# Attention on TensorE: the key projection of the second next unit stands between scores and outputs, in place of behind the transposes

### What is the reference?

```python
def _L0_xattn_ref(q, k, v, Wq, bq, Wk, bk, Wv, bv, Wo, bo):
    qh = (q @ Wq.T + bq).reshape(B, Nq, H, D).transpose(0, 2, 1, 3)
    kh = (k @ Wk.T + bk).reshape(B, Nkv, H, D).transpose(0, 2, 1, 3)
    vh = (v @ Wv.T + bv).reshape(B, Nkv, H, D).transpose(0, 2, 1, 3)
    scale = D ** (-0.5)
    attn = jax.nn.softmax(jnp.einsum('bhqd,bhkd->bhqk', qh, kh) * scale, axis=-1)
    out = jnp.einsum('bhqk,bhkd->bhqd', attn, vh)
    out = out.transpose(0, 2, 1, 3).reshape(B, Nq, C)
    return out @ Wo.T + bo

x = x + _L0_xattn_ref(_layernorm(x, axis=-1), ctx_1024, ctx_1024, ...)
...
```

### What does the change do?

In the step of unit U, `project_keys(U + 2)`, with the wait for the context in front of it, is issued behind the scores of U and ahead of the outputs of U-2. The value projection stays where it was. The other engines' programs are the same.

```diff
                     score(U, b, j)
+                    if not (last and b == BT - 1):
+                        if n % 2 == 0:
+                            pe.wait_ge(ctx_split, t * 4 + (b + 2))
+                        project_keys(U + 2, (b + 1) % 2, j)
                     if not (first and n < 2):
                         pe.wait_ge(probs, U)
                         outputs(U - 2, *UNITS[n - 2], t * 8 + n // 2 * 2)
...
                     if not (first and n == 0):
                         transpose_probs(U - 1, *UNITS[n - 1], t if n == 2 and not first else None)
                     if not (last and b == BT - 1):
-                        if n % 2 == 0:
-                            pe.wait_ge(ctx_split, t * 4 + (b + 2))
-                        project_keys(U + 2, (b + 1) % 2, j)
                         project_values(U + 2, (b + 1) % 2, j)
```

### What does the profiler show before the change?

How to read it: one execution, slowest core, us unless ns; L and a number is a source line. 1 busy time by engine, 2 the same in 40 slices (tenths; PEclk the granted TensorE clock), 3 DMA queues, 4 the chain that set the end, 5 groups by cost and what they waited for, 6 DMA issues and landing times.

```text
span 1182.7 us, 27576 instructions
## 1 busy us (share of the span) xinstructions
PE 951.8 (80%) x9101; PEld 718.7 (61%) x9102; DVE 711.4 (60%) x1444; ACT 556.1 (47%) x1186; POOL 718.4 (61%) x1025
## 2 busy tenths in 40 slices
PE   4656999999999999985587969656417999999994
PEld 3334677777777777763244636343305888888883
DVE  5423677777777777763849396862373663633343
ACT  0322566666666666652246463615104545454541
POOL 8389766666666666670226261664869999700495
PEclk9887899999999999997797989877657999999997
DMA  8000011111111111520000000210244555321325
GB/s 287 0 19 19 28 40 40 36 45 36 37 43 36 37 43 36 171 61 1 0 1 0 1 1 1 72 36 1 72 151 145 171 154 143 109 67 44 107 75 165
DMA packets 61194, 74.79 MB, mean 63 GB/s; under 512 B 4192, under 2 KB 54496, under 8 KB 60896
## 3 DMA queue, kind: packets, MB, share of 16 engines
q1 hardware_dynamic: 53728, 49.07, 13.9%
q0 software_dynamic: 7424, 25.17, 6.6%
HBM read 53.78 MB, written 20.45 MB: 63 GB/s over the span
## 4 chain that ended last, share of the span: by engine, by line
PE 62%; POOL 14%; DVE 9%; issue 6%; ACT 6%; DMA 1%; SPq 1%; DVEq 0%; POOLq 0%; ACTq 0%
PE PS L729 11%; PE PS L1168 10%; PE PS L1184 9%; PE PS L1665 6%; PE PS L1636 6%; PE PS L1653 6%; PE PS L1626 5%; PE PS L1680 4%; POOL arena L298 3%; POOL routed L345 1%; PE PS L1684 1%; DVE arena L1553 1%; PE PS L1594 1%; ACT arena L1438 1%; PE PS L1616 1%
## 5 line engine op out<-in xcount | busy, mean ns | idle before, releaser
L729 PE MATMUL PS<-arena 128*128 128x256 f16 (+2 forms) x1248 | 205.9, 331 | 49.4 <-POOL arena L298 41.6
L729 PEld LDWEIGHTS PS<-arena 128*128 128x128 f16 x1248 | 124.7, 106 | 128.9 <-POOL arena L298 44.1
L1438 ACT ACTIVATE arena<-PS 128x640 f16<-128x640 f32 x128 | 90.1, 704 | 185.1 <-PE PS L1684 185.1
L1130 DVE TENSOR_TENSOR arena<-arena 128x1024 f16<-128x1024 f32 x46 | 95.0, 2077 | 105.2 <-ACT arena L1026 105.2
L1534 DVE SCALAR_TENSOR_TENSOR arena<-PS,arena 128x640 f16<-128x640 f32 x128 | 105.4, 823 | 75.8 <-ACT arena L1438 75.8
L298 POOL TENSOR_TENSOR arena<-arena 128x512 f16<-128x512 f32 (+1 forms) x64 | 78.9, 1247 | 93.7 <-ACT arena L548 31.5
L1168 PE MATMUL PS<-arena 128*128 x1104 | 124.6, 273 | 11.2 <-issue 10.5
L1184 PE MATMUL PS<-arena 128*128 128x256 f16 x1104 | 126.4, 275 | 1.3 <-DVE arena L1113 0.7
L1168 PEld LDWEIGHTS PS<-arena 128*128 128x128 f16 x1104 | 105.9, 98 | 29.9 <-issue 17.2
L1563 DVE TENSOR_REDUCE arena<-PS 128x2 f32<-128x514 f32 x128 | 88.5, 692 | 55.9 <-PE PS L1653 55.9
L1184 PEld LDWEIGHTS PS<-arena 128*128 x1104 | 107.1, 99 | 17.2 <-issue 3.3
(11 more groups left out here) (228 smaller groups left out, 1763.4 us busy)
## 6 DMA issues: line engine op xcount, KB each, us to landing
arena<-in_ctx_t SPq DMA_DIRECT2D x64, 257.0 KB, 2.8
arena<-in_w POOLq DMA_DIRECT2D x16, 1024.0 KB, 6.2
returned<-arena SPq DMA_DIRECT2D x1, 5888.0 KB, 24.1
arena<-routed SPq DMA_DIRECT2D x23, 256.0 KB, 2.8
returned<-arena SPq DMA_DIRECT2D x23, 256.0 KB, 2.2
arena<-in_b SPq DMA_DIRECT2D x23, 128.0 KB, 3.2
arena<-in_w_all SPq DMA_DIRECT2D x1, 2312.0 KB, 12.7
arena<-in_x SPq DMA_DIRECT2D x4, 512.0 KB, 7.6
```

The lines of the kernel that those rows point to most:

```text
L729: ins = te.matmul(out, lhs(a), rhs(b), start=n == 0, stop=n == last)
L1438: s.activation(PT[:, HI], PS[:, 6:8].rearrange("p a n -> p (a n)")[:, 0:5 * P], ACT.Copy, scale=P_SCALE).then_inc(pt_hi, 1)
```

### How fast was the old version?

| what | before |
|---|---|
| median of three runs | 1185.0 us |
| profiled execution, its own time | 1184.5 us |
| span of the profiled execution | 1182.7 us |
| mean granted TensorE clock, share of full | 0.905 |
| TensorE busy, of the span | 951.8 us |
| VectorE / ScalarE / GpSimd busy | 711.4 / 556.1 / 718.4 us |
| 80 to 110 us (first tile): TensorE / GpSimd busy | 17.27 / 27.99 us of 30 |
| 230 to 290 us: TensorE / VectorE / ScalarE / GpSimd busy | 58.79 / 46.07 / 38.43 / 38.20 us of 60 |
| granted clock in those two stretches | 0.74 / 1.00 |

### What did the forecast say?

TensorE was taken to bound the attention at 3.37 us per unit; a key-bank loop of 3.91 us, 3.95 on average with the tile's output eviction, adds 118 x 0.58 = 68 us, giving 1253 us, range 1237 to 1273.

### Did it help?

New time over old: 1.0547, so slower.

The kernel after takes 1249.55 us (median of four runs, 1248.0 to 1250.05), the kernel before 1184.4 us beside it: a ratio of 1.0547, 95% interval 1.0529 to 1.0565. It is slower by 65 us; 1253 was forecast, with a range of 1237 to 1273.

The account below looks back on a forecast made before the run.

Parts of the forecast that it names:

- The bound before: Beyond the first tile TensorE bounds the attention, 3.37 us per unit; ScalarE waits 1.15 us per unit for the last transpose.
- Which wait would bind: At the key projection: it writes the bank the previous unit's key eviction reads and, with ScalarE 0.67 us later, must wait.
- The length of the loop: Once per unit: key projection 0.67, outputs to transposed probabilities 1.38, ScalarE to key eviction's end 1.80, hand-over 0.06; 3.91 us.
- The tile's output eviction: Adds perhaps 0.3 us to the loop once in eight units, so 3.95 us on average against 3.37.
- The sum: 118 key projections behind the first tile, whose eight units GpSimd holds, at 0.58 us each: 68 us.
- The clock: The new idle of about 0.7 us per unit is expected too short to lower the clock.
- The way to not slower: If the key bank were free when scores end, order costs nothing: about 1179 us; faster 0.04, within 0.2% 0.03.
- nothing else would bind: GpSimd, VectorE and the wait for context are far from 3.9 us per unit, so none of them should bind.

### Why was the prediction right, and the step in which it was not?

The main cause of the 65 us: the new order makes the key projection wait, in every unit behind the first tile, for the key eviction of the unit before, since both use one PSUM bank; and that eviction stands on ScalarE behind work that itself waits for what TensorE does after the key projection. TensorE and ScalarE then take turns, 3.92 us per unit in place of 3.23. With the order kept and a second bank for the keys (and one key column of 257 left out) the kernel took 1190.2 us against 1249.5; with the keys evicted first on ScalarE, and one bank, 1192.9.

- The bound before. It was said that TensorE bounds the attention at 3.37 us per unit and ScalarE has slack. The trace bore it out: 58.8 of 60 us busy on TensorE.
- Which wait would bind. It was said that the key bank, found free 1.2 us early before, would be wanted 0.1 us after its eviction and then, with ScalarE 0.67 us later, be late. In the kernel after TensorE waits 38.8 us at 64 of the 73 key projections between 150 and 440 us, 0.61 us each, released by the key eviction, and the weight load of the key projection, which runs ahead of it, waits for that eviction 73 times of 74; before, neither waited for it.
- The length of the loop. Said: 0.67 + 1.38 + 1.80 + 0.06 = 3.91 us; measured 0.68 + 1.38 + 1.81 + 0.05 = 3.92. Rows of the kernel before gave it this closely as the order inside each piece didn't change.
- The tile's output eviction. Said: 0.3 us once in eight units; measured 4.19 us in such a unit (286.45 to 290.64), 0.27 more than the others.
- The sum. Said: 118 units x 0.58 = 68 us; measured 65. The cost of a unit was right and the number of units that pay it in full was too high. By the evictions of the transposed probabilities a tile of eight units takes 31.57 us in place of 27.00, that is 0.57 per unit. Thirteen tiles add 59.5 us at this rate, but the one behind the first tile adds 3.4 and the last one 1.6, and the first tile ends 1.1 us earlier: together 63.4 us, the difference of the two profiled executions.
- The clock. Said: idle of 0.7 us per unit doesn't lower it. The granted clock was 1.00 in 200 to 440 us, with TensorE busy 204 of 240 us.
- The way to not slower. It was said that, were the bank free whenever the scores end, the order would cost nothing and give 1179 us. The condition was made true by a second bank and by the earlier eviction, and the kernel took 1190.2 and 1192.9, slower than before by 0.5% and 0.7%. This step was wrong: the transposed probabilities still come 0.67 us later, and once per tile, where VectorE splits the tile's outputs, TensorE waits longer for VectorE: with the early eviction 1.11 us at the value projection in place of 0.44, with the second bank 1.14 us at the scores in place of none. That the lateness causes these waits was read from VectorE's order of work and not tried by itself; that the order was not free with the bank out of the way was measured.

It was also said that nothing else would bind. That holds for this order alone. With the key projection behind the outputs and ahead of the transposes the key bank never held it up, yet the kernel took 1236.5 us: TensorE waited for the low part of the transposed probabilities (ScalarE writes them in f16, VectorE the remainder as a second f16 part), in a loop of 3.81 us that runs from outputs over transposes, ScalarE and VectorE to the next outputs. With VectorE's operation cut to half its columns that kernel took 35 us less (1201.4), and the kernel after the same time as with all of them (1248.8 against 1249.5). In its old place behind the transposes the projection had found its bank free for 1.2 us, and it stood ahead of neither the outputs nor the transposes of its step.

The Trainium skill, "Perfetto Trace Analysis", section Optimization Strategy, reads a gap that repeats on the engine that should be saturated as a possible lack of SBUF or PSUM for the next tile. Here the trace agrees: the same 0.61 us stands before 64 of 73 key projections. Its section Matmuls says that independent matmul groups should rotate through different PSUM banks, so that the eviction of one overlaps the next. The run with two banks agrees: the wait is gone, and 59 of 65 us with it.

### What carries over to other kernels?

When an operation moves in a pipeline over several engines, write down each closed chain from one step to the next (engine order, waits, single buffers), and add the operation to those that now pass through it: the longest sum against the engine's own work is the new period. Rows of the kernel before give that sum well, but every chain has to be summed, not only the one that the diff points at. A bank that is handed between two engines wants its eviction early in the other engine's order, or a second bank.

### What was not expected of the hardware?

- With keys and values both projected ahead of the outputs, TensorE ran six key matmuls in the stretch from 303.7 to 307.1 us of its trace and else waited. Its next matmuls took nearly twice as long (1.25 us from the first value matmul to the next group's first, against 0.66), and the granted clock was 0.68 in 308 to 312 us, that is for a part of them the lower of its two levels, 1.2 GHz, before it came back to 2.4 GHz (1.00). One unit per tile took 7.96 us so, where the others took 4.62 to 5.05. An idle of 0.61 us in every 3.92 us, in the kernel after, left the clock at 1.00.
- The loop through TensorE and ScalarE showed as idle time on three engines: per unit TensorE waited 0.61 us for ScalarE, ScalarE 1.84 us for TensorE, and VectorE 0.69 us for ScalarE and 0.60 to 0.83 us for TensorE, though VectorE isn't in the loop: its operation at half the columns changed nothing.
